# Order of the split products in the feed-forward's inner layers: pairs, or all high parts first

### What is the reference?

```python
h = silu(tlin(x, w1_w, w1_s)) * tlin(x, w2_w, w2_s)      # 256 -> 1024
h = gelu(tlin(h, h1_w, h1_s))                            # 1024 -> 1024, first inner layer
h = gelu(tlin(h, h2_w, h2_s))                            # 1024 -> 1024, second inner layer
out = tlin(h, w3_w, w3_s)                                # 1024 -> 256
# tlin(x, w, s) = einsum('bsi,oi->bso', x, w) * s, w with entries that are whole numbers times one factor
```

### Which lines change?

In the two inner layers each output block's sixteen products are issued in another order: first the eight with the high parts, then the eight with the low parts. Before, high and low of the same activation block followed each other, with the same weight tile. The waits of the first output block keep their conditions and stand ahead of the products with the high parts.

```diff
+            def product_by_part(ps, w, rhs, K, ready):
+                for q in range(parts):
+                    for k in range(K):
+                        if q == 0:
+                            ready(k)
+                        last = nc.tensor.matmul(ps, w[k], rhs[q][:, k, :], start=(k == 0 and q == 0),
+                                                stop=(k == K - 1 and q == parts - 1))
+                return last
...
-                        for k in range(KF):
+                        def ready(k):
                             if m == 0 and layer == 0:
                                 pe.wait_ge(h0_done if split else g_done, PRIMED + KF * c + k + 1)
                             if m == 0 and layer == 1:
                                 pe.wait_ge((split_done if split else gelu_done)[0], PRIMED + KF * c + k + 1)
-                            last = product(mm[m % 4][:], w[:, k, m * P:(m + 1) * P], src, k, KF)
+
+                        last = product_by_part(mm[m % 4][:], [w[:, k, m * P:(m + 1) * P] for k in range(KF)], src, KF, ready)
```

### What did one profiled run look like?

One profiled execution on the slowest core, in us unless ns is written; L12 is line 12 of the kernel. 1 busy time (PEld: TensorE's weight loads), 2 busy tenths in 40 slices (PEclk: granted clock), 3 DMA queues, 4 the chain that ended last, 5 costly groups with the idle time before them and its releaser, 6 DMA issues. The chain is left out here.

```text
span 2356.4 us, 32665 instructions
## 1 busy us (share of the span) xinstructions
PE 2030.5 (86%) x10598; PEld 1513.3 (64%) x10599; DVE 1278.2 (54%) x2884; ACT 713.4 (30%) x1302; POOL 427.4 (18%) x404
## 2 busy tenths in 40 slices
PE   5888618998888938997997998994899999999997
PEld 4777618998888934444444444442678788788785
DVE  2556536576666564566565566454343554454453
ACT  2333202232222213552452443442531221222221
POOL 0033252012222023203202311110110110110110
PEclk9999759999999968998997999897999999999998
DMA  4122132222222123212211311212400000000000
GB/s 143 55 89 72 54 127 78 74 76 74 74 78 74 36 88 82 58 50 51 75 44 36 84 33 33 57 33 89 147 10 9 19 10 10 18 18 9 10 10 10
DMA packets 75537, 129.13 MB, mean 55 GB/s; under 512 B 9264, under 2 KB 58672, under 8 KB 73776
## 3 DMA queue, kind: packets, MB, share of 16 engines
q1 hardware_dynamic: 51040, 70.76, 9.7%
q0 software_dynamic: 14336, 47.50, 7.0%
q10 hardware_dynamic: 10064, 9.70, 1.2%
HBM read 80.49 MB, written 34.60 MB: 49 GB/s over the span
## 5 line engine op out<-in xcount | busy, mean ns | idle before, releaser
L1591 PE MATMUL mO<-mprob,mv 128*64 128x512 f32 (+3 forms) x768 | 336.2, 527 | 0.5 <-ACT mprob L1718 0.5
L1718 ACT ACTIVATE mprob<-mST 128x512 f32<-128x512 f32 (+3 forms) x384 | 184.9, 490 | 397.1 <-PE mST L1576 270.6
L1853 DVE TENSOR_REDUCE mnmax<-mS 128x1 f32<-128x128 f32 (+7 forms) x256 | 189.3, 755 | 167.0 <-PE mS L1554 166.5
L1248 ACT ACTIVATE eh<-epsH,ebias 128x256 f32<-128x256 f32 x288 | 136.8, 475 | 408.5 <-PE epsH L1212 354.1
L192 PE MATMUL fmm<-fha,fh 128*128 128x512 f32 x1024 | 245.3, 399 | 11.7 <-ACT fh L287 6.2
L192 PE MATMUL fmm<-fhb,fh 128*128 128x512 f32 x1024 | 242.0, 396 | 1.7 <-ACT fh L287 1.7
L192 PEld LDWEIGHTS fmm<-fha,fh 128*128 128x128 f32 x1024 | 192.7, 189 | 64.3 <-ACT fh L287 6.7
L1573 PEld LDWEIGHTS mST<-mq_rows,mk_rows 128*128 128x128 f32 x384 | 74.1, 193 | 231.0 <-ACT mprob L1718 153.4
L192 PEld LDWEIGHTS fmm<-fhb,fh 128*128 128x128 f32 x1024 | 191.5, 188 | 48.2 <-ACT fh L287 2.2
L327 ACT ACTIVATE fg<-fmm,fscl 128x512 f32<-128x512 f32 x128 | 88.0, 688 | 385.9 <-PE fmm L192 385.9
L277 POOL TENSOR_TENSOR fha<-fg,fha 128x512 fp32r<-128x512 f32 x64 | 82.5, 1290 | 605.4 <-ACT fha L297 605.4
(11 more groups left out here) (277 smaller groups left out, 4079.1 us busy)
## 6 DMA issues: line engine op xcount, KB each, us to landing
first_expert<-expert_weights_dram POOLq DMA_DIRECT2D x8, 2048.0 KB, 8.1
mchecked<-ffn_weights_dram SPq DMA_DIRECT2D x32, 352.0 KB, 3.1
fstaged<-ffn_weights_dram SPq DMA_DIRECT2D x20, 512.0 KB, 4.1
ex<-slots_dram SPq DMA_DIRECT2D x37, 256.0 KB, 2.7
results_dram<-ey ACTq DMA_DIRECT2D x37, 256.0 KB, 2.1
mq_rows<-mq_hi POOLq DMA_DIRECT2D x64, 128.0 KB, 2.5
axs<-xT_dram SPq DMA_DIRECT2D x4, 1024.0 KB, 7.1
axin<-x_dram SPq DMA_DIRECT2D x4, 1024.0 KB, 6.2
```

The costliest lines, as they stand in the source:

```text
L1248: nc.scalar.activation(h[:, m % 4], psH[m % 4][:], ACT.Relu, bias=bias[:, b, m:m + 1]).then_inc(h_act, 1)
L1591: nc.tensor.matmul(O[half][:2 * HD, off:], v1[:, t, :], prob[c % 3][:, off:], start=(t == 0), stop=True, skip_group_check=(t > 0)).then_in ...
L1718: nc.scalar.activation(prob[c % 3][:, off:], ST[c % 2][:, off:], ACT.Exp).then_inc(ex, 1)
L1853: nc.vector.tensor_reduce(nmax[:, i:i + 1], S[i % 2][:, :(i + 1) * P], X, ALU.max, negate=True).then_inc(mx, 1)
```

### What were the times without the change?

| | |
|---|---|
| time, median of 3 runs | 2359.61 us (2358.81 to 2369.32) |
| span of the profiled execution | 2356.4 us |
| busy over the span | PE 86%, PEld 64%, DVE 54%, ACT 30%, POOL 18% |
| PE in one token block, 2000.5 to 2085.2 us | 83.59 of 84.70 us |
| granted TensorE clock there | 1.00 |

### What was expected?

The prediction took TensorE to bound the kernel where the change acts, one 512-column product every 0.234 us. Its sum was 2359.6 + 11.4 (first inner layer) + 3.5 (second) = 2374.5 us, range 2367 to 2381.

### Faster or slower?

The kernel now needs 1.1% more time.

The changed kernel takes 2382.54 us (median of 5 runs, 2377.22 to 2391.48) against 2358.81 us before (median of 5 runs): ratio 1.0111, 95% interval 1.0085 to 1.0137, so some 20 to 32 us slower. The profiled execution has a span of 2379.1 us. Both programs have 32665 instructions in the trace.

The account below looks back on a forecast made before the run.

Parts of the forecast that it names:

- New weight tiles for every product at the same pace: Inner layers: with a new weight tile for each product, TensorE's pace was to stay at 0.234 us a product.
- Seven products more behind the last wait of the first inner layer: First inner layer, first output block: 7 x 0.234 = 1.63 us added in seven of eight token blocks, 11.4 us.
- A new wait of 0.5 us in the second inner layer: Second inner layer: 7 products last until 1963.54, VectorE's last split ends at 1963.97; some 0.5 us wait, 7 times, 3.5 us.
- Behind the waits TensorE keeps its pace: Behind both inner layers' waits: TensorE runs without a gap to the next layer, at 0.234 us a product; nothing recovers the delay.

### Why was the prediction wrong?

**The main cause of the measured outcome.** The kernel took 2382.54 us where 2374.5 were predicted; inside the traces the feed-forward from its second token block on took 25.3 us more than before, where 14.9 were predicted. The low parts are the last to arrive, and the change put all waits for them onto the first eight products of an output block: 7 products can run ahead of the last wait, where 14 could. With the new order kept and only the waits split, so that products with the high parts wait for the high part alone, the kernel took 2364.14 us, and 2.7 us of the 25.3 us were left; with the new order in seven of eight output blocks and pairs in the one that waits, it took 2362.21 us, and 0.7 us were left. Of the 25.3 us some 15.5 are this lost head start, and 9.3 are TensorE at half clock behind the pause that it opened.

**New weight tiles for every product at the same pace: held.** 112 products in the new order took 0.233 us each. The evidence for it, 0.119 us a product in the down-projection, was from products of 256 columns, half as long, and the pace carried over. The Trainium skill, "TensorE: Matmul & The Clock Gate", Part 2, step 1, says that the next weights load while the present product runs; the trace agrees: where only the waits were split, 476.81 us of weight loads and 585.70 us of products fit into a stretch of 595.30 us.

**Seven products more behind the last wait of the first inner layer, 1.63 us in seven token blocks, 11.4 us: held.** 1.62 us a block, 11.3 us. The first token block did not pay, since there the weights come last, as was said: its first inner layer took 1701.81 - 1667.50 = 34.31 us, and 1704.74 - 1670.48 = 34.26 us before.

**A new wait of 0.5 us in the second inner layer, 3.5 us: nearly.** The times that it was read from give 0.43 us, rounded up. It cost 0.60 us a block, 4.2 us; with pairs put back in the first layer's waiting output block, and this wait alone left, the kernel took 2365.29 us, 4.5 us more in the trace.

**Behind the waits TensorE keeps its pace: this step failed.** The prediction expected 0.234 us a product throughout and nothing more behind a wait than the products themselves; the clock behind a pause stood in its sum at nothing. There is indeed no gap, but the granted clock falls to 0.50 for some 3 us behind the first inner layer's pauses of 0.56 and 1.14 us, in six of the last seven token blocks: 1.55 us each, 9.3 us. With products that nobody reads in the pauses, the wait as long as ever, the clock stayed at 1.00 in all seven blocks, and the stretch from the second token block on was 7.1 us shorter. That is read from the traces; the whole time was 2381.16 us with the pauses filled and 2383.25 us without, not told apart by their intervals, as the filling costs time elsewhere. So the sum came to 14.9 us where 25.3 were measured in the trace and 24 in the medians.

The profile before gave no warning in this place: its pauses of 0.32 to 0.42 us left the clock at 1.00, and even one of 2.67 us did. But the row of granted clocks on its page falls to 5 and 6 tenths in other slices, and in the first token block of this feed-forward the clock was 0.50 for the 4 us behind each of two pauses, of 5.38 and 6.23 us; behind the first, 64 products of the up-projection took 17.54 us in place of 15.10. A pause that a change makes several times longer is priced with the clock behind it as a term of its own, or at least the range has to hold it.

### What carries over to other kernels?

When the order of products inside an accumulation is changed, count for each operand how many products can run ahead of its last wait; the products moved behind the wait are the price, and waits go onto the products that need the part, not onto the first that touches its block. A pause of TensorE may cost its clock behind it as well as its own length: read the granted clock in the stretch right behind a pause, and not the block's mean, which showed only 0.98 here. And filling a pause with idle products mended the clock here but not the wait, and by the whole time the gain was not told apart from nothing.

### What was not expected of the hardware?

The length of a pause alone does not tell whether the clock falls. Pauses of 0.56 and 1.14 us with one product between them left it at 1.00 in the second token block and took it to 0.50 in the other six, in both traces of the change. A pause of 2.67 us ahead of the first token block's down-projection left the 64 products behind it at 7.80 us before, and at 9.08 and 9.33 us in the two traces of the kernel whose pauses were filled with products that nobody reads. The start of these products before, and the stretch behind the pause (bounds: length, busy us and count of PE, PEld, DVE, ACT and POOL, then the granted clock, DMA share, GB/s):

```profile
1738.41 7.80 PE L263 MATMUL fmm<-fw,fha 128*128 128x256 f32 x64 [2.67 <-ACT fw L287]
1738.40:1740.40 2.00, 1.99 (x16) 1.99 (x17) 0.58 (x1) 0.00 (x0) 0.00 (x0) 1.00 0.00 0
```

And in the filled kernel's second trace, with the granted clock at 0.60:

```profile
1740.24 9.33 PE L276 MATMUL fmm<-fw,fha 128*128 128x256 f32 x64 [2.67 <-ACT fw L300]
1740.00:1743.00 3.00, 2.76 (x14) 2.76 (x15) 0.78 (x2) 0.19 (x1) 0.00 (x0) 0.60 0.00 0
```

What sets which pause is hit stays open. In that trace this drop is some 1.5 us of the 3.2 us by which the filled kernel's first token block was longer than the changed kernel's.

The filled kernel had a gap of 1.64 us in one trace and 1.70 us in the other at the first product behind the loop's jump back, put down to no engine; the changed kernel, with eight products fewer in each block, had none there. The Trainium skill, "Runtime: NRT & Kernel Launch", section "Instruction fetch mechanics", says that a taken branch stalls for the fetch of its target where that target is outside the two pages of instructions at hand; the place of the gap agrees with that, and no run here tested it.
